# GpSimd's expert tiles written out, with row numbers read in place

**Profiler page.** How to read it: one execution, slowest core, us unless ns; L and a number is a source line. 1 busy time by engine, 2 the same in 40 slices (tenths; PEclk the granted TensorE clock), 3 DMA queues, 4 the chain that set the end, 5 groups by cost and what they waited for, 6 DMA issues and landing times. The chain is left out here.

```text
span 368.7 us, 9030 instructions
## 1 busy us (share of the span) xinstructions
PE 335.7 (91%) x2558; PEld 315.3 (85%) x2558; DVE 288.2 (78%) x905; ACT 223.6 (61%) x529; POOL 221.0 (60%) x305
## 2 busy tenths in 40 slices
PE   7999899999999989968799999999999999999750
PEld 3889799999999779867799999999999999999650
DVE  4664578888889878785888888988988988888950
ACT  4573544444443366855588688688787778878600
POOL 2183103222222348669897787787888888876751
PEclk9899999999999999999999999999999999999965
DMA  8999944333332164865557557656656756755121
GB/s 258 329 349 349 422 176 134 119 118 120 120 121 73 41 212 112 250 140 160 163 151 231 163 153 244 172 150 228 181 155 208 202 156 190 220 159 142 17 29 14
DMA packets 31811, 63.88 MB, mean 173 GB/s; under 512 B 3566, under 2 KB 21948, under 8 KB 31660
## 3 DMA queue, kind: packets, MB, share of 16 engines
q1 hardware_dynamic: 24300, 54.90, 45.5%
q0 software_dynamic: 6416, 7.66, 10.8%
q10 hardware_dynamic: 1072, 1.05, 0.9%
HBM read 55.72 MB, written 7.88 MB: 173 GB/s over the span
## 5 line engine op out<-in xcount | busy, mean ns | idle before, releaser
L664 PE MATMUL psum<-xT_slot,w_now 128*128 128x128 f32 x928 | 110.8, 278 | 4.2 <-ACT xT_slot L1256 2.1
L664 PEld LDWEIGHTS psum<-xT_slot,w_now 128*128 128x128 f32 x928 | 105.8, 192 | 9.0 <-issue 5.5
L1265 ACT ACTIVATE hT_sb<-psum,b1T 128x128 f32<-128x128 f32 x232 | 65.7, 365 | 47.2 <-PE psum L664 20.3
L1357 POOL TENSOR_TENSOR rstd<-var,minus_half 128x1 f32<-128x1 f32 x40 | 54.8, 1370 | 19.6 <-DVE var L889 13.7
L1365 POOL DMA_INDIRECT slots<-ent,slot_i x22 | 23.9, 1084 | 53.2 <-DVE ent L930 42.6
L1401 POOL DMA_INDIRECT out<-y_out,row_now x29 | 48.9, 1686 | 6.5 <-issue 6.2
L1389 POOL TENSOR_TENSOR xb_slot<-x_slot,norm_sb 128x256 f32 (+1 forms) x29 | 45.6, 1572 | 3.0 <-PE psum L642 3.0
L673 PE MATMUL psum<-w_hi_even,h_hi_even 128*128 128x256 f32 x120 | 36.3, 302 | 5.6 <-DVE h_lo_even L1053 5.6
L1044 DVE TENSOR_TENSOR w_lo_even<-w_sb,w_hi_even 128x1024 fp32r<-128x1024 f32 x30 | 36.5, 1219 | 0.8 <-issue 0.8
L1044 DVE TENSOR_TENSOR w_lo_odd<-w_sb,w_hi_odd 128x1024 fp32r<-128x1024 f32 x28 | 35.9, 1284 | 0.7 <-issue 0.7
L1032 DVE SCALAR_TENSOR_TENSOR y_mid<-y_mid,rstd,norm_sb 128x256 f32<-128x256 f32 x29 | 21.3, 735 | 19.1 <-POOL rstd L1357 19.1
(11 more groups left out here) (187 smaller groups left out, 834.8 us busy)
## 6 DMA issues: line engine op xcount, KB each, us to landing
w_now<-w SPq DMA_DIRECT2D x29, 1024.0 KB, 5.1
w_sb<-w SPq DMA_DIRECT2D x8, 1024.0 KB, 11.7
adj_sb<-adj SPq DMA_DIRECT2D x10, 677.0 KB, 4.1
norm_sb<-norm_rows SPq DMA_DIRECT2D x1, 3072.0 KB, 16.6
out<-x_res SPq DMA_DIRECT2D x11, 128.0 KB
xf_rows<-xf_now SPq DMA_DIRECT2D x11, 128.0 KB
xf_early<-xf_now SPq DMA_DIRECT2D x7, 128.0 KB, 1.8
x_res<-x SPq DMA_DIRECT2D x3, 256.0 KB, 5.3
```

Of the source, the lines that this page charges most:

```text
L664: m = pe.matmul(psum[:, 2 * u + b, f * P:(f + 1) * P], w1_now[:, u, c, at:at + P], xT_slot[:, u, c, :], start=(c == 0), stop=(c == DC - 1))
L1265: m = act.activation(hT_sb[:, c * P:(c + 1) * P], psum[:, 2 * u + b, f * P:(f + 1) * P], ACT.Relu, bias=bias[:, c:c + 1])
L1357: pool.tensor_tensor(rstd2[:], var2[:], minus_half[:, 0:1], ALU.pow).then_inc(done, 1)
```

**Timings so far.**

| what | value |
|---|---|
| time, median of 3 runs | 368.03 us |
| time of the profiled execution | 370.51 us |
| its span | 368.7 us |
| TensorE busy | 335.7 us, 91% |
| VectorE busy | 288.2 us, 78% |
| ScalarE busy | 223.6 us, 61% |
| GpSimd busy | 221.0 us, 60% |
| mean granted TensorE clock | 0.975 of full speed |

**Computes.**

```python
x = x + attention(layernorm(x), adj, adj)          # N = 1354, D = 256
xf = layernorm(x)
gate_vals, idx = top_k(xf @ router_w, 2)
gates = softmax(gate_vals)
out = zeros_like(xf)
for e in range(8):                                 # F = 1024
    h = relu(xf @ w1[e] + b1[e]) @ w2[e] + b2[e]
    y = layernorm(xf + h, gamma[e], beta[e])       # per row
    out = out + sum(where(idx == e, gates, 0)) * y
x = x + out
```

**Patch.** The row numbers of a tile are no longer copied into a column of their own: the indirect DMAs take them from slot_row in place. The dummy products (hold) are left out, and the two waits of a scatter-add change places. The loop over steps 6 to 25 of GpSimd is written out, so that every tile number is a constant. The other engines keep their loops.

```diff
-        held_pool = place("held_pool", [P, 1])
...
-        row_now = [place(f"row_now_{u}", [P, 1], I32) for u in range(2)]
-        token_now = [place(f"token_now_{u}", [P, 1], I32) for u in range(2)]
...
-            def hold():
-
-                pool.tensor_tensor(held_pool[:], minus_half[:, 0:1], minus_half[:, 0:1], ALU.mult)
-
...
             def gather(i, u, table):
-                pool.tensor_copy(token_now[u][:], slot_row[:, bass.ds(i, 1)]).then_inc(token_ready, 1)
-                pool.wait_ge(token_ready, i + 1)
-                hold()
-                pool.indirect_dma_start(x_slot[:, u], None, table, bass.IndirectOffsetOnAxis(ap=token_now[u][:, 0:1], axis=0))\
+                pool.indirect_dma_start(x_slot[:, u], None, table, bass.IndirectOffsetOnAxis(ap=slot_row[:, i:i + 1], axis=0))\
                     .then_inc(x_gathered[u], 16)
 
             def add_bias(i, u):
 
-                e = pool.value_load(tile_expert_i[0:1, bass.ds(i, 1)], min_val=0, max_val=E - 1)
+                e = pool.value_load(tile_expert_i[0:1, i:i + 1], min_val=0, max_val=E - 1)
                 pool.wait_ge(xT_done, i + 1)
-                pool.tensor_tensor(xb_slot[:, bass.ds(i % XB_RING, 1), :], x_slot[:, u:u + 1],
+                pool.tensor_tensor(xb_slot[:, i % XB_RING:i % XB_RING + 1, :], x_slot[:, u:u + 1],
                                    norm_sb[:, bass.ds(e, 1), 0, :], ALU.add).then_inc(xb_ready, 1)
                 pool.wait_ge(xb_ready, i + 1)
 
             def add_rows(i, u, first=False):
 
-                pool.tensor_copy(row_now[u][:], slot_row[:, bass.ds(i, 1)]).then_inc(index_ready, 1)
+                pool.wait_ge(y_ready, i + 1)
                 if not first:
                     pool.wait_ge(sum_added, 16 * i)
-                pool.wait_ge(index_ready, i + 1)
-                pool.wait_ge(y_ready, i + 1)
-                hold()
-                pool.indirect_dma_start(out, bass.IndirectOffsetOnAxis(ap=row_now[u][:, 0:1], axis=0),
+                pool.indirect_dma_start(out, bass.IndirectOffsetOnAxis(ap=slot_row[:, i:i + 1], axis=0),
                                         y_out[:, u], None, compute_op=ALU.add).then_inc(sum_added, 16)
...
-            with pool.Fori(6, SLOT_TILES - 4, 2) as i:
-                step(i, 0)
-                step(i + 1, 1)
+            for i in range(6, SLOT_TILES - 3):
+                step(i, i % 2)
```

More of the change, by code:

```diff
@@ L312, in block_kernel @@
         slots_ready = sem("slots_ready")
-        token_ready = sem("token_ready")
         xb_ready = sem("xb_ready")
@@ L327, in block_kernel @@
         y_ready = sem("y_ready")
-        index_ready = sem("index_ready")
         dve_setup = sem("dve_setup")
```

**Predicted.** Three loops run at almost the same pace, with scatter-adds 7.03 us apart and TensorE nearly full. Gains of 0.22 us for some 21 tiles (4.6 us) plus 0.4 us once gave 368.0 - 5.0 = 363.0 us, range 359.5 to 366.5.

**After the run.** Faster: a run takes 3.9% less time than it did.

The kernel after takes 353.89 us (median of 7 runs, 353.47 to 357.03) against 368.03 us (median of 7 runs, 366.69 to 371.01). The ratio is 0.9609, 95% interval 0.9573 to 0.9645, a gain of 14.1 us where 5.0 were forecast. The profiled execution, the longest of the seven, has a span of 355.2 us (before: 368.7).

The account below looks back on a forecast made before the run.

Parts of the forecast that it names:

- the serial chain of landing, dummy product and next issue: Between scatter-adds, 7.03 us apart: landing to next issue was to shrink from 0.46 to about 0.15 us.
- the transfer's 6.57 us: Scatter-add from issue to landing: kept at 6.57 us, so the chain could turn in about 6.7 us.
- another phase against the weight load: Scatter-add stretched on meeting the next weight load: 0.1 us a tile net loss, about 370 us; slower by over 1% 0.05.
- the gain from the dummy products: On GpSimd: of the removed copies and products, only the product between landing and issue lies on the chain, 0.19 us.
- the copies at nothing: Two copies leave GpSimd; only a dummy product was placed on the chain, and the copies got no gain of their own.
- the fetching of written-out code: GpSimd's written-out loop: more instructions to fetch, taken to be hidden, with no time charged.
- VectorE's wait for rstd: VectorE's loss of 0.63 us a tile to GpSimd's rstd was to go, as rstd comes 0.3 us earlier.
- TensorE to set the pace afterwards: After the change TensorE, already busy 19.67 of 20 us, was to set the pace, with xT_slot delivered in time.
- TensorE's idle time and the chain: Bounds on gain a tile: about 0.12 us from TensorE's idle share, 0.3 us from the chain; 0.22 us taken.
- 0.4 us on the end: Behind the last tile's y_out: 0.4 us gained once for the dummy product there.
- the change of the order of the waits: Before the scatter-add: waiting for y_ready ahead of the earlier scatter changes nothing, the transfer being the later.

Follow-up runs that it names:

- both hindrances taken away: Kernel before, from tile 6 VectorE's first w_lo half reading one SBUF input, from tile 2 first-layer weight loads cut to 32 KB: 356.62 us, ratio 0.9713.

**Why the direction was right and the size wrong.**

The main cause of the gain is that the copy of the row numbers ahead of the scatter-add is gone. Put back alone into the kernel after, with the wait for it, it takes the time from 353.89 to 367.00 us, against 368.03 us before. It cost that much by what it sets off, not by its work: GpSimd's small reads of SBUF that came up while VectorE ran w_lo or h_lo (the low parts of the second layer's operands, each the difference of two tiles in SBUF; w_lo comes in two halves a tile) ended only with it. The copy (0.18 us when free) lasted until VectorE's second w_lo ended, 1.21 us in all, and the scatter-add that takes its numbers started only behind h_lo, 0.83 us after the copy where no landing was in the way (the kernel after with the copy back and weight loads of 32 KB, 366.23 us at 7.04 us a tile). This second delay decides: with a dummy product alone put back right before the scatter-add, the product was held for 1.20 us too, but the scatter-add, which takes nothing from it and waits for no semaphore of it, followed after 0.16 us, and the time was 355.89 us. In the kernel before the gather's issue ended later, so the copy was held only for its last part (0.24 us); the dummy product behind it ended with h_lo, and the scatter-add again started 0.28 us behind h_lo.

From there two hindrances followed, where the kernel after takes 6.65 us a tile with TensorE busy throughout (20.00 of 20 us): with only the first of them left the pace was 7.04 us, with only the second 6.81 us. First, the scatter-add's issue ran past the start of the next tile's first w_lo, and rstd (the power -1/2 of the layer norm), which VectorE needs, came out only behind that w_lo (0.42 us behind it in the kernel before), so that VectorE waited 0.63 us in every tile. Second, the scatter-add moved its data under the weight load and landed after 6.2 us (6.5 in the kernel before) in place of 4.5, which held back the next one where nothing else did.

This fits the Trainium skill, "SBUF — State Buffer", section "Who interferes with whom": a VectorE instruction with two SBUF inputs contends with a GpSimd instruction that reads SBUF. The trace agrees in the held copy (1.21 us beside a w_lo of 1.22 us), and so does the run in which the first w_lo read one input from PSUM: rstd ended 2.24 us after the scatter-add's start in place of 2.96, and the time fell to 362.26 us with every instruction of GpSimd as before.

Point by point:

- The prediction took the serial chain of landing, dummy product and next issue as what sets the pace, with only 0.46 us of its 7.03 us not transfer. This step failed. With the weight loads cut to 32 KB the transfer landed after 3.8 us in place of 6.5 and the time stayed at 368.26 us, as the dummy product ended 0.05 us behind h_lo with either landing (286.83 against 286.78 us; before, 288.40 against 288.35); with a dummy product put back ahead of the scatter-add in the kernel after, the pace stayed at 6.64 us. The landing was late because the scatter-add was issued 0.7 us before the weight load. It was a second hindrance beside the wait for rstd: rstd's hindrance lessened alone gave 6.81 us a tile, the landing's removed alone 7.04, both 6.66.
- It took the transfer's 6.57 us as fixed, and feared only that another phase against the weight load would stretch it. The dependence was right and the sign wrong: issued some 4 us ahead of the load, it landed after 4.5 us.
- It took the gain from the dummy products, and put the copies at nothing. This was wrong. Without the products, in the written-out kernel with copies, the time was 368.57 us (ratio 1.0003, interval 0.9974 to 1.0031).
- It took the fetching of written-out code as hidden. This held: writing out alone gave 367.75 us, ratio 1.0005.
- It expected VectorE's wait for rstd to go and TensorE to set the pace afterwards. Both held: no such wait between 210 and 320 us, and TensorE busy for 20.00 of 20 us. The reason for the first was another one than the 0.3 us it gave.
- It bounded the gain by TensorE's idle time and the chain to 0.12 to 0.3 us a tile and took 0.22. This was mis-sized: it was 0.39 us a tile, 8.2 us over 21 tiles. A busy time of 19.67 in 20 us hid most of it; 167 instructions in the window against 177 after showed 1.1 of the 20 us.
- It put 0.4 us on the end. This was mis-sized: it was 4.9 us behind the last transposes. Before, TensorE stood 2.98 us waiting for VectorE's last h_lo and then ran the last 24 products at half clock (granted 0.50, 5.5 us); after, it waited 0.29 us and ran them at full clock in 3.1 us. That VectorE's lag by its waits for rstd led to this is read from the traces and was not tried by itself. The wait for this h_lo was 2.5 to 3.0 us in every kernel with a pace of 6.81 us or more, and 1.12 us with both hindrances taken away.
- It took the change of the order of the waits as doing nothing. The runs are consistent with it: the kernel after with the copy back has the new order and the old time.

Left open: why the scatter-add started 0.83 us after the copy's recorded end and just behind h_lo (0.27 us), where behind a dummy product, from whose result it takes nothing, it started 0.16 us later in the first half of h_lo. Both are measured; what makes the difference is not, and the copy was never tried without the wait for it. And with both hindrances gone but the copies kept, the time was 356.62 us (0.9674 to 0.9752 of before), 2.7 us above the kernel after, though the pace was the same; the traces place 1.3 us of it in and behind the last 21 tiles. Whether the gather's copy or its dummy product alone costs anything was not tried.

**What to carry to other kernels.**

A cheap GpSimd instruction whose result an indirect DMA takes, ahead of work on which VectorE depends, had its cost here from the VectorE instructions with two SBUF inputs that ran beside it, not from its own work: look in the timeline for GpSimd rows that end within 0.05 us of such an instruction's end, or, as rstd did in the kernels with a pace of 7.04 to 7.06 us, some 0.4 us after it. When several engines run at almost the same pace, a step that stays at the same 7.04 us while a transfer in it lands 2.7 us earlier tells that another hindrance holds the same pace; try them in pairs before believing the chain of waits. Take TensorE's room from instructions per window or from the distance between repeated rows, not from its busy share.

**What the runs showed of the hardware.**

- A GpSimd copy of 128 numbers took 0.18 us free and 1.21 us beside a VectorE subtraction with two SBUF inputs of 1.22 us. rstd took 0.80 us free, 1.87 us against such an instruction, and 1.16 us when the same instruction read its second input from PSUM; the last two records each begin some 0.5 us before the scatter-add's issue ends.
- A scatter-add of 128 KB landed in 6.5 us when a 1 MB load was issued 0.74 us after it, in 4.5 us (median) when the load came some 4 us after it, and in 3.8 us with loads of 32 KB.
- GpSimd takes the row numbers of a scatter-add from a strided column as well as from a copy: the issue took 1.60 us with a copy and 1.98 to 2.35 us in place (1.87 us with a dummy product ahead), and the kernel was the faster one all the same.
- In the kernel before TensorE's granted clock was 1.00 from 330 to 347.7 us; behind the pause of 2.98 us that followed it was 0.50 over the last 24 products. Behind pauses of 0.29 us (the kernel after) and 1.12 us (both hindrances taken away) it was 1.00 over the same products.
